# Expert attention with the values as weights of their product, and the inverse row sums in the routing weights

### Which function is being tuned?

```python
rw = _gating(hidden_states, sim_matrix, gates)           # [t, 16] routing weights
q = einsum('btc,ech,bte->bth', hidden_states, q_proj, rw)
k = einsum('btc,ech,bte->bth', hidden_states, k_proj, rw)
v = einsum('btc,ech,bte->bth', hidden_states, v_proj, rw)
scores = einsum('bqh,bkh->bqk', q, k) * scale            # then the causal mask
attn = softmax(scores, axis=-1)
ao = einsum('bqk,bkh->bqh', attn, v)                      # [t, 128]
out = einsum('bth,ehc,bte->btc', ao, o_proj, rw)
```

### Which lines change?

The product of probabilities and values has its operands exchanged: the values are the weights and `pT` is moved, so bank 6 receives the sum already turned, channels on partitions. It is not divided; ScalarE copies the high half straight from bank 6 and VectorE forms the low half from it. VectorE multiplies the 16 routing weights of each query by the inverse sum (`rw_inv`, two rows deep), and these scale the experts' outputs. The step that turned `ao`, its use of the shared PSUM bank `misc`, and its places in the order of that bank are gone.

```diff
@@ places / misc_order: "aoT" is no longer a use of the bank misc
-                if i:
-                    yield ("aoT", layer, i - 1)
...
-        yield ("aoT", layer, NT - 1)
@@ ScalarE
                 act.wait_ge(out_filled, n * GT + c + 1)
...
+                act.wait_ge(rw_inv_ready, n + 1)
...
-                                   scale=rw[:, i, OE * c + e:OE * c + e + 1]).then_inc(out_scaled_act, 1)
-
-            def aoT_copy(stage, i):
-                take("aoT", stage, i)
-                n = NT * (stage == STAGE_F1) + i
+                                   scale=rw_inv[:, i % 2, OE * c + e:OE * c + e + 1]).then_inc(out_scaled_act, 1)
+
+            def aoT_copy(layer, i):
+                n = NT * layer + i
+                act.wait_ge(pT_used, weighed(layer, i))
                 if n:
                     act.wait_ge(out_filled, GT * n)
-                act.activation(aoT[:, HI, :], misc[:, 0:P], ACT.Copy).then_inc(aoT_hi_ready, 1)
+                act.activation(aoT[:, HI, :], bank(6)[:, 0:P], ACT.Copy).then_inc(aoT_hi_ready, 1)
@@ TensorE
-                    if k0 == GN * ((L - 1) // GN) and i > 1:
-                        turn_output(stage, layer, i - 2)
...
-                        pe.wait_ge(ao_ready, NT * layer + i)
+                        pe.wait_ge(aoT_ready, NT * layer + i)
...
-                    last = pe.matmul(bank(6)[:, 0:D], pT[:, n % PT_RING, P * a:P * a + P], fv[:, j, :],
+                    last = pe.matmul(bank(6)[:, 0:P], fv[:, j, :], pT[:, n % PT_RING, P * a:P * a + P],
                                      start=j == 0, stop=j == i)
...
-            def turn_output(stage, layer, i):
-                pe.wait_ge(ao_ready, NT * layer + i + 1)
-                transposes(("aoT", stage, i), [misc[:, 0:P]], [ao[:, i % 2, :]], ident[:, :])
@@ VectorE
-                dve.tensor_tensor(aoT[:, LO, :], misc[:, 0:P], aoT[:, HI, :].bitcast(F32), ALU.subtract)\
+                dve.tensor_tensor(aoT[:, LO, :], bank(6)[:, 0:P], aoT[:, HI, :].bitcast(F32), ALU.subtract)\
                     .then_inc(aoT_ready, 1)
 
-            def attend_f(layer, i):
+            def weights_f(layer, i):
+
                 n = NT * layer + i
                 dve.wait_ge(fprobs_ready, n + 1)
                 after(dve.reciprocal(f_inv[:, i:i + 1], f_sum[:, i:i + 1]))
-                dve.wait_ge(pT_used, weighed(layer, i))
-                dve.tensor_scalar(ao[:, i % 2, :], bank(6)[:, 0:D], f_inv[:, i:i + 1], None, ALU.mult).then_inc(ao_ready, 1)
+                if n > 1:
+                    dve.wait_ge(out_scaled_act, E // SHARES * (n - 1))
+                dve.tensor_scalar(rw_inv[:, i % 2, :], rw[:, i, :], f_inv[:, i:i + 1], None, ALU.mult).then_inc(rw_inv_ready, 1)
```

More of the change, by code:

```diff
@@ L271, in misc_order @@
     for place in places():
-        if place[0] in ("v", "aoT"):
+        if place[0] == "v":
             out.append((place[0], FFN_STAGE[place[1]], place[2]))
@@ L448, in hybrid_block_kernel @@
         at_end = PT_RING * GN
-        ao = after_q[:, at_end:at_end + 2 * D].rearrange("p (r d) -> p r d", r=2)
+        rw_inv = after_q[:, at_end:at_end + 2 * E].rearrange("p (r e) -> p r e", r=2)
         out_sum = [after_q[:, at_end + 2 * D:at_end + 4 * D].rearrange("p (r d) -> p r d", r=2),
@@ L527, in hybrid_block_kernel @@
         pT_used = sem("pT_used")
-        ao_ready, aoT_hi_ready, aoT_ready = sem("ao_ready"), sem("aoT_hi_ready"), sem("aoT_ready")
+        rw_inv_ready, aoT_hi_ready, aoT_ready = sem("rw_inv_ready"), sem("aoT_hi_ready"), sem("aoT_ready")
         out_filled, out_scaled = sem("out_filled"), sem("out_scaled")
@@ L561, in misc_copied @@
             layer = int(at[0] == STAGE_F1)
-            if kind == "aoT":
-                return aoT_ready, NT * layer + at[1] + 1
             if kind == "v":
@@ L937, in expert_attention @@
                         if i:
-                            aoT_copy(stage, i - 1)
+                            aoT_copy(layer, i - 1)
                         for c in range(min(2, i // GT + 1)):
@@ L951, in expert_attention @@
                         beside("T", layer, i, 3)
-                aoT_copy(stage, NT - 1)
+                aoT_copy(layer, NT - 1)
                 for c in range(1, GT, SHARES):
@@ L1284, in expert_outputs @@
                 last.then_inc(out_filled, 1)
-            def turn_output(stage, layer, i):
-                pe.wait_ge(ao_ready, NT * layer + i + 1)
-                transposes(("aoT", stage, i), [misc[:, 0:P]], [ao[:, i % 2, :]], ident[:, :])
             def row(stage, layer, i):
-                if i == NT:
-                    turn_output(stage, layer, i - 1)
                 for kind, c in row_steps(i):
@@ L1310, in expert_attention @@
                             scores_f(stage, layer, i + 1)
-                        else:
-                            turn_output(stage, layer, i - 1)
                         row(stage, layer, i)
@@ L1669, in sum_experts @@
                 dve.wait_ge(out_filled, (NT * layer + i) * GT + c + 1)
+                dve.wait_ge(rw_inv_ready, NT * layer + i + 1)
                 if c == 0 and NT * layer + i > 1:
@@ L1677, in sum_experts @@
                     if e < 2:
-                        dve.tensor_scalar(o, src, rw[:, i, e:e + 1], None, ALU.mult).then_inc(out_scaled, 1)
+                        dve.tensor_scalar(o, src, rw_inv[:, i % 2, e:e + 1], None, ALU.mult).then_inc(out_scaled, 1)
                     else:
                         dve.wait_ge(out_scaled, n - 1)
-                        dve.scalar_tensor_tensor(out=o, in0=src, scalar=rw[:, i, e:e + 1], in1=o,
+                        dve.scalar_tensor_tensor(out=o, in0=src, scalar=rw_inv[:, i % 2, e:e + 1], in1=o,
                                                  op0=ALU.mult, op1=ALU.add).then_inc(out_scaled, 1)
@@ L1718, in expert_attention @@
                             sum_experts(stage, layer, i - 1, 2)
-                        attend_f(layer, i)
+                        weights_f(layer, i)
                         beside("T", layer, i, 3)
```

### Where does the old version spend its time?

One profiled execution on the slowest core, in us unless ns is written; L12 is line 12 of the kernel. 1 busy time (PEld: TensorE's weight loads), 2 busy tenths in 40 slices (PEclk: granted clock), 3 DMA queues, 4 the chain that ended last, 5 costly groups with the idle time before them and its releaser, 6 DMA issues.

```text
span 1187.5 us, 17667 instructions
## 1 busy us (share of the span) xinstructions
PE 1051.4 (89%) x6096; PEld 600.4 (51%) x6096; DVE 811.5 (68%) x2063; ACT 626.0 (53%) x1274; POOL 207.1 (17%) x302
## 2 busy tenths in 40 slices
PE   7889988789999989978999888898879899889996
PEld 3533322222223223336888665565556688666764
DVE  5788989889988888637666365756586666355442
ACT  2354566567788868852333355554433233255544
POOL 3221132510000000001000043323230000044323
PEclk9798999899999999989999899999989999899999
DMA  4000001100001000013333000010022333000000
GB/s 135 1 2 1 1 1 37 36 2 1 1 1 54 1 1 2 1 37 108 124 125 124 1 1 1 0 55 1 2 71 90 107 123 124 4 4 6 10 9 10
DMA packets 18233, 42.08 MB, mean 35 GB/s; under 512 B 3008, under 2 KB 7664, under 8 KB 18144
## 3 DMA queue, kind: packets, MB, share of 16 engines
q1 hardware_dynamic: 16160, 39.98, 9.9%
q10 hardware_dynamic: 1696, 0.56, 0.3%
q0 software_dynamic: 288, 0.41, 0.2%
HBM read 39.57 MB, written 1.31 MB: 34 GB/s over the span
## 4 chain that ended last, share of the span: by engine, by line
PE 63%; DVE 22%; ACT 8%; issue 4%; POOL 2%; DMA 0%; ACTq 0%; POOLq 0%; DVEq 0%
PE psum L1203 21%; PE psum L1072 10%; DVE m_part L1443 9%; PE psum L1281 6%; PE psum L1053 6%; PE psum L1024 4%; PE psum L1236 4%; PE psum L971 3%; PE psum L1271 3%; DVE fm L1664 2%; ACT o_sb L912 2%; ACT probs L787 2%; DVE xn L1358 1%; PE psum L1031 1%; PE psum L1020 1%
## 5 line engine op out<-in xcount | busy, mean ns | idle before, releaser
L1443 DVE TENSOR_REDUCE m_part<-psum 128x1 f32<-128x384 f32 (+4 forms) x620 | 346.2, 617 | 56.8 <-PE psum L1024 42.8
L787 ACT ACTIVATE probs<-psum 128x512 f32<-128x512 f32 x544 | 293.8, 601 | 135.5 <-PE psum L1053 107.2
L1024 PE MATMUL psum<-kT,after_q 56*128 56x128 bf16 (+3 forms) x832 | 188.5, 315 | 21.6 <-DVE m_part L1443 19.3
L1053 PE MATMUL psum<-after_q,kT 59*128 59x512 bf16 x544 | 169.7, 387 | 19.9 <-ACT probs L787 18.1
L888 ACT ACTIVATE xs_halves<-after_a 128x512 fp32r<-128x512 f32 x128 | 80.9, 632 | 151.2 <-DVE after_a L1558 85.6
L1072 PE MATMUL psum<-probs,v_ones 128*32 128x512 f32 x1088 | 147.3, 614 | 0.0
L1281 PE MATMUL psum<-w_expert_o,aoT 128*128 128x512 f32 x384 | 119.8, 426 | 23.4 <-ACT after_q L928 8.1
L1567 DVE TENSOR_TENSOR xs_halves<-after_a,xs_halves 128x512 fp32r<-128x512 f32 x128 | 89.1, 696 | 64.5 <-ACT xs_halves L888 64.5
L1203 PE MATMUL psum<-xs_halves,w_expert_q 128*128 128x512 f32 x384 | 114.4, 406 | 17.5 <-ACT xs_halves L888 17.5
L1053 PEld LDWEIGHTS psum<-after_q,kT 59*128 59x128 bf16 x544 | 41.7, 95 | 152.0 <-ACT probs L787 110.6
L685 POOL TENSOR_TENSOR qkv<-o_sb,v_ones 128x512 f32<-128x512 f32 x32 | 41.1, 1284 | 442.5 <-ACT v_ones L912 442.5
(11 more groups left out here) (219 smaller groups left out, 1238.7 us busy)
## 6 DMA issues: line engine op xcount, KB each, us to landing
rb<-rw_rows SPq DMA_DIRECT2D x43, 512.0 KB, 3.7
turn<-rw_rows SPq DMA_DIRECT2D x21, 512.0 KB, 3.7
X<-in_L_attn_a_x_dram SPq DMA_DIRECT2D x4, 256.0 KB, 6.3
out_dram<-X SPq DMA_DIRECT2D x4, 256.0 KB, 2.3
rw_rows<-rwT ACTq DMA_DIRECT2D x8, 32.0 KB, 1.6
sq_junk<-in_L_attn_b_W_U_dram POOLq DMA_DIRECT2D x1, 128.0 KB, 2.7
w_v<-in_L_attn_b_W_V_dram POOLq DMA_DIRECT2D x1, 128.0 KB, 6.0
w_qkv<-in_L_attn_a_Wq_dram ACTq DMA_DIRECT2D x1, 64.0 KB, 3.0
```

The lines of the kernel that those rows point to most:

```text
L787: act.activation(probs[:, n % P_RING, :], st_bank(n), ACT.Exp, scale=SCALE_A).then_inc(probs_ready, 1)
L1024: last = pe.matmul(mx_bank(n)[:, w * a:w * a + w], qT[lo:lo + QK_ROWS, AT[i] % Q_RING, P * (j0 + a):P * (j0 + a) + P], kT[lo:lo + QK_ROWS, ...
L1053: last = pe.matmul(st_bank(n), kT[lo:lo + ST_ROWS, P * j:P * j + P], qT[lo:lo + ST_ROWS, AT[i] % Q_RING, w * x:w * x + w], start=True, sto ...
L1443: dve.tensor_reduce(m_part[:, j0:j0 + nj, r, piece], mx_bank(n)[:, 0:nj * nk * P].rearrange("p (a b) -> p a b", a=nj), AX_X, ALU.max).then ...
```

### How long did it take before?

| | before |
|---|---|
| median of 3 runs | 1198.13 us (1193.53 to 1199.45) |
| profiled execution: time, span | 1189.33 us, 1187.5 us |
| TensorE busy | 1051.4 us (89%) |
| VectorE busy | 811.5 us (68%) |
| ScalarE busy | 626.0 us (53%) |
| 695 to 870 us (rows of layer 0): TensorE busy, granted clock | 145.79 of 175 us, 0.96 |
| 1035 to 1188 us (rows of layer 1): TensorE busy, granted clock | 131.95 of 153 us, 0.97 |

### What was expected?

TensorE was taken as the busiest engine, so its removed work and its waits counted. Transposes 5.5, waits 7 and last rows 1 made about 13 us: 1185 us forecast, 1176 to 1194 for 8 times in 10.

### Did it help?

Change in run time: -1.0%.

| | before | after |
|---|---|---|
| median of 4 runs | 1198.16 us (1193.53 to 1199.45) | 1183.88 us (1178.00 to 1190.06) |
| ratio to before | | 0.9900, 95% interval 0.9869 to 0.9931 |
| profiled execution: time, span | 1189.33 us, 1187.5 us | 1184.29 us, 1182.5 us |
| TensorE busy | 1051.4 us (89%) | 1054.3 us (89%) |
| VectorE busy | 811.5 us | 809.2 us |

The kernel became 14.3 us faster. The two profiled executions differ by only 5.0 us of span, because the code ahead of the change went the other way in this pair: the first maximum of layer 0's rows starts at 673.37 us before and at 679.90 us after. From 30 to 60 us the granted clock was 0.80 of the full one before and 0.59 after, in code that the change does not touch. From that first maximum to the end it is 514.13 us before and 502.60 us after: 11.5 us gained.

What follows compares the result with a forecast made beforehand.

Steps and rivals of the forecast that it cites:

- What TensorE waits for stands almost all before the output product: In both expert attentions' rows, TensorE's waits stand almost all before the output product: 10.9 us in layer 1, 11.0 in layer 0.
- About half of the waits before the output product, 7 us: Of the 6.1 and 7.7 us of waits not due to the probabilities' copy, about half goes: 7 us.
- 0.15 to 0.2 us a transpose, 5 to 6 us in all: Removing one TensorE transpose a row saves 0.15 to 0.2 us each, 5 to 6 us over 32 rows.
- The last row of each layer, 0.5 us: Each layer's last row loses a multiplication and a transpose from its chain, about 0.5 us each.
- VectorE's smaller multiplication matters only through these waits: VectorE's smaller multiplication counts only through TensorE's waits before the output product; no size of its own.
- The wait for the copy of the probabilities stays: TensorE's wait for this copy, 4.8 us in layer 1 and 3.3 in layer 0, stays, hanging on its own transposes.
- The feared loss by side steps standing ahead of the maximum in layer 0: Layer 0's side steps start earlier on VectorE and hold up more rows than are helped, ending at about 1205 us.
- the earlier copy: Both aoT halves are made while the scores run, so the maximum follows the mask at once: 7 us of waits saved.

Runs made afterwards that it cites:

- the late copy: Kernel after, with ScalarE's copy of the high half also waiting until the mask of the next scores is done: 1193.24 us.
- VectorE's part: Kernel after, with VectorE again waiting for a row's last product, then doing an unused 128x128 operation on SBUF data: 1188.31 us.
- all three: Kernel after, with 30 unused transposes, the held-back ScalarE copy, and VectorE's wait and operation all put back: 1199.81 us, ratio to before 1.0015.

### Why was the prediction right in its total and wrong in its terms?

The kernel took 1183.88 us, against 1185 forecast, in a range of 1176 to 1194.

The main cause of the measured outcome is that the two halves of the turned sum are made earlier. They no longer pass through a multiplication on VectorE, a transpose on TensorE and the end of the next scores, so VectorE can take the next maximum sooner after the mask ends: in a late row 0.03 us after it instead of 0.50. With only ScalarE's copy of the high half held back until the next mask was done, and no work added, the kernel took 1193.24 us: 9.4 of the 14.3 us were gone, or about 8.1 of 10.5 when runs are compared at an equal mean granted clock (an estimate from all runs). In the full-clock rows (the 21 of 30 steps from one row's maximum to the next in which TensorE had its full clock) this alone lost 5.30 us, where the kernel before stands 6.93 us above the kernel after.

Point by point:

- "What TensorE waits for stands almost all before the output product": this was misread. In the rows of layer 1 TensorE was idle for 21.05 of 153 us before the change and in those of layer 0 for 29.2 of 175 us, and only 10.9 and 11.0 us of that stood before the output product's matmuls.
- "About half of the waits before the output product, 7 us": the mechanism was right, the place where I looked for its size was not. Those matmuls' idle time fell only from 10.9 to 9.8 us in layer 1 and from 11.0 to 10.6 us in layer 0; without the wait for the copy of the probabilities, from 6.1 to 5.4 and from 7.7 to 5.9 us, which is 2.5 us. Yet layer 1's stretch from first to last maximum fell from 124.27 to 119.68 us. In one late row the weight load of the third block of transposes waited 0.64 us for VectorE before and 0.22 us after, while the matmul behind it showed only 0.20 us of idle time before; but where on TensorE the rest of the gain lay, the records do not show. The Trainium skill, in Perfetto Trace Analysis, section Identifying the Most-Contended Engine, says that matmul busy time is no good measure of how close a kernel is to its roofline, because pipelined instructions look smaller in the trace; here it did not tell the two kernels apart, with TensorE at 89% in both.
- "0.15 to 0.2 us a transpose, 5 to 6 us in all": mis-sized. Put back alone, the transposes cost 0.08 us a row in the full-clock rows (1.70 us for 21), which makes some 2.6 us for 32, and about 2.9 us of the total at an equal clock. Their median, 1184.15 us, hides this, as those runs had a mean granted clock of 0.964 against 0.961. A recorded 273 to 289 ns is the length of one matmul seen alone, and by this cost most of it overlaps the neighbours.
- "The last row of each layer, 0.5 us": 0.7 us at the end of layer 1 (1.54 us from value product to output product before, 0.83 after).
- "VectorE's smaller multiplication matters only through these waits": this held in layer 1, where a wait and an operation of 0.28 us put back on VectorE cost nothing (108.07 against 108.20 us). In layer 0 they cost 1.62 us in the full-clock rows, most of all by shifting a side step (a step of the gating or the recurrence, laid between the rows) into GpSimd's way. That is not quite the removed work, since it read SBUF and not PSUM, so what the removal itself was worth there stays open.
- "The wait for the copy of the probabilities stays": it did, 4.8 and 4.4 us in layer 1, 3.3 and 4.7 us in layer 0.
- The feared loss by side steps standing ahead of the maximum in layer 0 did not come as a whole: its full-clock rows fell from 93.14 to 89.43 us. Two of the steps between them did become longer, 14.35 to 14.84 us and 17.51 to 18.24 us, the second at a granted clock of 0.81 instead of 0.90.

Two terms erred in opposite directions: the transposes too large (5 to 6 us against some 2.6 to 2.9), the earlier copy too small (7 us against 8.1 to 9.4). The close total owes something to that, which is luck, and something to the clock. How much of the 14.3 us is the code's and how much the clock's cannot be told to the microsecond: from the first maximum on, the two traces differ by 11.5 us, and at an equal mean clock the runs differ by about 10.5.

### What carries over to other kernels?

Ask of a removed or delayed operation what stood behind it on its engine: here a subtraction of 0.3 us on VectorE, which waited for a turned operand, held back a maximum of 2 us and with it an exponential and a product. Letting a product come out in the layout that its consumer needs, and moving a per-row factor to a place that is multiplied anyway, takes links out of the chain, and here the links were worth more than the work (8.1 us for the late copy against 2.9 us for the transposes, at an equal clock). A removed matmul is to be counted by what a spare one costs when it is put in, not by its recorded length.

### What did the runs show of the hardware?

A VectorE operation with both inputs in SBUF took 1.77 us instead of 0.68 us where a GpSimd operation of 1.26 us had begun 0.04 us ahead of it; where VectorE began 0.17 us first, it took 0.68 us and GpSimd's took 1.65 us. The Trainium skill, in SBUF — State Buffer, section SBUF: two separate sides, says that a VectorE operation with two SBUF inputs and a GpSimd operation that reads SBUF share a pair of ports under an exclusive lock, so that the one that starts first holds it for its whole instruction and the other is blocked. Both traces agree in who was slowed; the 1.77 us are a little less than the rest of GpSimd's 1.26 us and the 0.68 us one after the other.

In layer 0's first three steps from row to row the length went with the mean granted clock, between the levels of 1.2 and 2.4 GHz: 11.48 us at 0.85 after the change, 12.02 us with VectorE's part put back and 12.15 us with the transposes, both at 0.72, 12.50 us at 0.73 before it, 13.72 us with the late copy and 13.87 us with all three, both at 0.63. Whether a longer wait lowered the clock or the lower clock lengthened the step is not settled here.

A transpose of 128x128 put between other matmuls, waiting for nothing, cost 0.08 us a row at the full clock, while its record says 0.27 us.
